# A two-layer transformer block with routed experts: the bridge to the experts as one sequence, routed sums of the last pairs by diagonal matmuls, copies and norms in another order

### What does this kernel compute?

```python
x = x + attn0(ln(x), qk, ov)                      # one head, causal
x = x + xattn0(ln(x), ctx, ctx, mask, ...)        # 16 heads of 16
x = x + ffn0(ln(x), ...)                          # 4 of 16 blocks of 64 per token
x = x + attn1(ln(x), ...)                         # 16 heads, adds ln(x) too
x = x + xattn1(ln(x), ctx, ctx, cell, ...)        # window 64, rotary, norm ahead of the output projection
x = x + moe(ln(x), ...)
...
def moe(x):                                       # 2048 tokens
    shared_out = swiglu(x, ws_gate, ws_up, ws_down)      # inner size 256, every token
    scores = sigmoid(x @ gate_weight.T)                  # 8 experts
    topk_w, topk_idx = top_k(scores, 2)
    topk_w = topk_w / (topk_w.sum(-1) + 1e-20) * 2.5
    return shared_out + sum_over_the_two(topk_w * swiglu_of_expert(x, topk_idx))   # inner size 128
```

### What does the change do?

The bridge is no longer made of units 41 to 45 but written out as one sequence for each engine, and runs the shared expert of pairs 0 to 4 only; that of pairs 5, 6 and 7 runs after the tiles. The two halves of a shared down-projection now accumulate in one PSUM bank, so `X` gets one addition for each pair, not two. For pairs 5 to 7 GpSimd builds 12 diagonal matrices of the tokens' shares while the tiles run, and TensorE adds the routed rows into the same bank with them. Pairs 0 to 4 are all summed by VectorE; GpSimd has no sums left. The hidden activations have 8 buffers (in `mb0` and `mb1`), not 3. In stage 0 the norm of unit `U+2` goes ahead of the residual of unit `U-2` on VectorE. In stages 3 and 4 ScalarE's `part2` (the copies of the turned queries and heads) goes ahead of the second group of exponentials in the second half of a unit. The read-back and the output are issued in another order.

```diff
 BINS = (E - 1) * REGION + (TILES - REGION // P) * P
 WIDE = D + 2
-AHEAD = 6
+AHEAD = 5
 NEG = -1.0e30
...
         nmT = [mask4[:].rearrange("p b s -> p (b s)").bitcast(BF16)[:, r * T:(r + 1) * T] for r in two]
         sg = [t[:].rearrange("p j s -> p (j s)") for t in sh]
-        hm = [t[:].rearrange("p j s -> p (j s)") for t in (pr0[0], pr0[1], pT0[0])]
+        hm = [t[:].rearrange("p b s -> p (b s)").bitcast(F32)[:, r * T:(r + 1) * T] for t in (mb0, mb1) for r in range(4)]
+        diag = Wx[:].rearrange("p i c d -> p (i c d)")
+        diag = [diag[:, i * P:(i + 1) * P] for i in range(2 * TOPE * (PAIRS - AHEAD))]
         bst5 = sb("bst5", [P, 2, 6])
...
         block = stack.enter_context(nc.Block())
 
-        UNITS = 5 * PAIRS + AHEAD
+        UNITS = 5 * PAIRS + 1
         ATT = {1: 0, 3: 1, 4: 2}
...
                 last.then_inc(filled[b], 1)
 
-            def shared_down(p, e):
-                b, n = begin(("pj", "ov")[e], "d", p, e)
-                pe.wait_ge(drained[b], n - 1)
-                pe.wait_ge(*emptied("e", p, e))
-                for j in two:
-                    last = mm(bank[b][:, j * D:(j + 1) * D], hm[(SH * p + e) % 3][:, j * S:(j + 1) * S], Wsd[:, e, :],
-                              start=True, stop=True)
+            def shared_down(p):
+
+                b, n = begin("ov" if p < AHEAD else "pj", "d", p)
+                pe.wait_ge(drained[b], n - 1)
+                if p >= AHEAD:
+                    pe.wait_ge(diag_done, 2 * TOPE * (p - AHEAD + 1))
+                for j in two:
+                    for e in range(SH):
+                        pe.wait_ge(*emptied("e", p, e))
+                        last = mm(bank[b][:, j * D:(j + 1) * D], hm[(SH * p + e) % 8][:, j * S:(j + 1) * S], Wsd[:, e, :],
+                                  start=e == 0, stop=p < AHEAD and e == SH - 1)
+                    if p >= AHEAD:
+                        pe.wait_ge(s_routed[2 * p + j], 16)
+                        for k in range(TOPE):
+                            last = mm(bank[b][:, j * D:(j + 1) * D], diag[2 * TOPE * (p - AHEAD) + TOPE * j + k],
+                                      routed[2 * p + j][:, k, :], start=False, stop=k == TOPE - 1)
                 last.then_inc(filled[b], 1)
...
                     up2(U, 2 * m + 1)
                 elif stage(U) == 5:
-                    (shared_up, shared_down)[m // 2](U - 5 * PAIRS, m % 2)
+                    if m < SH:
+                        shared_up(U - 5 * PAIRS, m)
 
...
                 if stage(U - 1) in (3, 4):
                     turn_heads(U - 1)
-                if U == 43:
-                    totals()
                 if U == FOLD:
...
 
             pe.wait_ge(s_const, 48)
-            for U in range(-3, UNITS + 2):
+            for U in range(-3, UNITS):
                 if U == -1:
...
                 for j in two:
                     half(U, j)
+            shared_up(1, 0)
+            gate(6)
+            rank(5)
+            shared_up(1, 1)
+            shared_down(0)
+            turn5(7)
+            rank(6)
+            shared_up(2, 0)
+            gate(7)
+            shared_up(2, 1)
+            shared_down(1)
+            rank(7)
+            shared_up(3, 0)
+            totals()
+            shared_up(3, 1)
+            shared_down(2)
+            shared_up(4, 0)
+            shared_up(4, 1)
+            shared_down(3)
+            shared_down(4)
             pe.wait_ge(tab_done, 3)
...
                     turn_hidden(t - 1)
             for p in range(AHEAD, PAIRS):
-                shared_up(p, 0)
-                if p > AHEAD:
-                    shared_down(p - 1, 0)
-                    shared_down(p - 1, 1)
-                shared_up(p, 1)
-            shared_down(PAIRS - 1, 0)
-            shared_down(PAIRS - 1, 1)
+                for e in range(SH):
+                    shared_up(p, e)
+            for p in range(AHEAD, PAIRS):
+                shared_down(p)
 
...
                 i = SH * p + e
                 dve.wait_ge(sg_done, i + 1)
-                v.tensor_tensor(hm[i % 3], sg[i % 2], bank[b][:, T:2 * T], ALU.mult).then_inc(drained[b], 1)
-
-            def shared_added(p, e):
-                b, n = spot["d", p, e]
+                v.tensor_tensor(hm[i % 8], sg[i % 2], bank[b][:, T:2 * T], ALU.mult).then_inc(drained[b], 1)
+
+            def shared_added(p):
+                b, n = spot["d", p]
                 dve.wait_ge(filled[b], n)
-                if e:
-                    dve.wait_ge(*emptied("d", p, e - 1))
                 v.tensor_tensor(xp(p), twice(b), xp(p), ALU.add).then_inc(drained[b], 1)
...
             def dense(U, m):
                 if stage(U) == 5:
-                    (shared_gated, shared_added)[m // 2](U - 5 * PAIRS, m % 2)
+                    if m < SH:
+                        shared_gated(U - 5 * PAIRS, m)
 
...
                 if stage(U - 1) == 0:
                     inverse_sums0(U - 1)
+                if stage(U) == 0:
+                    x_norm(U + 2)
                 if stage(U - 2) == 0:
...
                 if late(U, 35) is not None:
                     choose(late(U, 35))
-                if U == 43:
-                    table()
                 if U == FOLD:
...
 
             def alone0(U):
-                if stage(U + 2) in (0, 1, 2, 3):
+                if stage(U + 2) in (0, 1, 2, 3) and stage(U) != 0:
                     x_norm(U + 2)
...
                 for j in two:
                     half(U, j)
+            shared_gated(1, 0)
+            norm5(7)
+            settle(5)
+            choose(6)
+            shared_gated(1, 1)
+            shared_added(0)
+            settle(6)
+            shared_gated(2, 0)
+            choose(7)
+            shared_gated(2, 1)
+            shared_added(1)
+            settle(7)
+            shared_gated(3, 0)
+            table()
+            shared_gated(3, 1)
+            shared_added(2)
+            shared_gated(4, 0)
+            shared_gated(4, 1)
+            shared_added(3)
+            shared_added(4)
             shares()
...
                         routed_added(p, 2 * p + j, k)
 
-            for p in range(AHEAD, PAIRS):
-                shared_gated(p, 0)
-                if p > AHEAD:
-                    shared_added(p - 1, 0)
-                    shared_added(p - 1, 1)
-                shared_gated(p, 1)
-            for p in (1, 3):
-                pair_added(p)
-            shared_added(PAIRS - 1, 0)
-            shared_added(PAIRS - 1, 1)
-            for p in (4, 5, 6, 7):
-                pair_added(p)
+            shared_gated(5, 0)
+            shared_gated(5, 1)
+            shared_gated(6, 0)
+            shared_gated(6, 1)
+            pair_added(0)
+            shared_gated(7, 0)
+            pair_added(1)
+            shared_gated(7, 1)
+            pair_added(2)
+            pair_added(3)
+            shared_added(5)
+            pair_added(4)
+            shared_added(6)
+            shared_added(7)
 
...
                 if attends(Z):
                     copy_out(oT[k][:], "O", Z, k)
+                if j == 1 and f in (3, 4):
+                    part2(U)
                 if f in ATT:
                     exps(U, 4 * j + 1)
                 dense(U, 2 * j)
-                (part0, part2)[j](U)
+                if not (j == 1 and f in (3, 4)):
+                    (part0, part2)[j](U)
                 if f in ATT:
...
                 for j in two:
                     half(U, j)
+            shared_silu(1, 0)
+            gates(6)
+            shared_silu(1, 1)
+            turned5(7)
+            shared_silu(2, 0)
+            gates(7)
+            shared_silu(2, 1)
+            for p in range(3, AHEAD):
+                for e in range(SH):
+                    shared_silu(p, e)
             for t in range(-2, TILES):
...
                 for m in range(4):
                     slot(U, m)
+            inverse(mv5[1], ve5, rstd5[1], mv5_done, ve5_done, rstd5_done, 7)
+            for p in (5, 6, 7):
+                count(p)
+                scatter(p)
+            pool.wait_ge(comb_done, 1)
             for t in range(TILES):
                 tile_scatter(t)
-            pool.wait_ge(comb_done, 1)
-            for p in (0, 2):
-                pool.wait_ge(*emptied("d", p, 1))
-                for b in (2 * p, 2 * p + 1):
-                    pool.wait_ge(s_routed[b], 16)
-                    for k in two:
-                        last = g.tensor_scalar(routed[b][:, k, :], routed[b][:, k, :], comb[:, b, k:k + 1], None, ALU.mult)
-                    last.then_inc(half_added[p], 1)
-                for b in (2 * p, 2 * p + 1):
-                    pool.wait_ge(half_added[p], b % 2 + 1)
-                    g.tensor_tensor(X[:, b, :], X[:, b, :], routed[b][:, 0, :], ALU.add).then_inc(half_added[p], 1)
-                for b in (2 * p, 2 * p + 1):
-                    pool.wait_ge(half_added[p], b % 2 + 3)
```

(15 more changed lines are left out.)

### Where does the old version spend its time?

The page is one execution under the profiler, slowest core; times in us unless marked ns, Lnnn a source line. Parts: engine busy times, 40 slices in busy tenths (PEclk is TensorE's granted clock), DMA queues, the critical chain, the costliest instruction groups (busy, mean ns, idle before and its releaser), DMA issues.

```text
span 840.3 us, 16847 instructions
## 1 busy us (share of the span) xinstructions
PE 762.8 (91%) x6033; PEld 614.4 (73%) x6033; DVE 509.7 (61%) x1386; ACT 423.4 (50%) x1254; POOL 325.7 (39%) x457
## 2 busy tenths in 40 slices
PE   4889999999899989999999999998999869999992
PEld 3777777776687878877777777777777658878871
DVE  3565677767423333147766676676777775656647
ACT  2345676776522222357677656666556655423320
POOL 3232222232214222322323245555577732615546
PEclk9999999999999999999999999999999998999997
DMA  8802234322232235000000012000010010235537
GB/s 321 341 1 70 71 79 121 81 70 71 63 77 71 70 107 102 12 1 3 2 1 2 2 51 77 13 14 2 14 40 26 14 39 13 82 92 164 163 115 268
DMA packets 57424, 61.44 MB, mean 73 GB/s; under 512 B 21280, under 2 KB 48160, under 8 KB 56320
## 3 DMA queue, kind: packets, MB, share of 16 engines
q1 hardware_dynamic: 53936, 51.03, 19.9%
q0 software_dynamic: 3408, 9.34, 3.3%
HBM read 31.10 MB, written 29.27 MB: 72 GB/s over the span
## 4 chain that ended last, share of the span: by engine, by line
PE 70%; ACT 14%; DVE 10%; issue 2%; DMA 1%; POOL 1%; another core or an unknown queue 0%; SPq 0%; DVEq 0%; POOLq 0%; ACTq 0%
PE pj L364 10%; ACT pr L1372 9%; PE pj L357 8%; PE pj L450 8%; PE ov L526 7%; PE sc L513 7%; PE sc L439 6%; PE sc L680 4%; PE sc L654 3%; PE pj L351 3%; PE sc L434 3%; PE ov L461 3%; DVE mx L931 2%; PE ov L694 2%; PE ov L364 2%
## 5 line engine op out<-in xcount | busy, mean ns | idle before, releaser
L1372 ACT ACTIVATE pr<-sc,mx 128x128 f32<-128x128 f32 x768 | 217.0, 412 | 84.6 <-DVE mx L931 84.6
L931 DVE TENSOR_REDUCE mx<-sc 128x4 f32<-128x512 f32 x192 | 119.2, 683 | 41.6 <-PE sc L439 41.5
L450 PE MATMUL pj<-idn,pr 128*128 128x128 f32 x768 | 120.1, 280 | 16.5 <-ACT pr L1372 12.1
L450 PEld LDWEIGHTS pj<-idn,pr 128*128 128x128 f32 x768 | 87.8, 142 | 44.1 <-issue 20.8
L938 DVE COPY pT<-pj 128x512 f32<-128x512 f32 x128 | 87.4, 686 | 39.3 <-PE pj L450 37.0
L1535 POOL TENSOR_SCALAR ve<-mv 128x2 f32<-128x2 f32 x40 | 14.0, 350 | 191.4 <-DVE mv L877 191.1
L1390 ACT ACTIVATE hT<-sc,vecs 128x256 f32<-128x256 f32 x64 | 30.4, 474 | 97.2 <-PE sc L513 97.2
L526 PE MATMUL ov<-W,hT 128*128 128x256 f32 x256 | 60.6, 382 | 4.4 <-DVE X L980 4.4
L513 PE MATMUL sc<-xnT,W 128*128 128x256 f32 x256 | 64.1, 380 | 0.0
L1551 POOL TENSOR_SCALAR kM<-kraw,vecs 128x256 f32<-128x256 f32 x64 | 34.6, 554 | 66.7 <-ACT kraw L1358 66.7
L1358 ACT ACTIVATE pT<-pj 128x512 f32<-128x512 f32 (+1 forms) x72 | 41.3, 574 | 32.3 <-PE pj L450 31.5
(11 more groups left out here) (231 smaller groups left out, 1524.9 us busy)
## 6 DMA issues: line engine op xcount, KB each, us to landing
sorted_x<-more_xT SPq DMA_DIRECT2D x15, 1152.0 KB, 7.4
kM<-sorted_x SPq DMA_DIRECT2D x39, 129.0 KB
cT<-in_ctxT SPq DMA_DIRECT2D x16, 256.0 KB, 3.4
W<-in_w SPq DMA_DIRECT2D x2, 1024.0 KB, 14.0
cT<-in_ctx SPq DMA_DIRECT2D x8, 256.0 KB, 3.0
W<-in_w_gu SPq DMA_DIRECT2D x1, 2048.0 KB, 8.8
hT<-routed_y SPq DMA_DIRECT2D x8, 256.0 KB, 6.1
out_x<-X SPq DMA_DIRECT2D x8, 256.0 KB, 2.2
```

The costliest lines, as they stand in the source:

```text
L450: last = tr(bank[b][:, i * S:(i + 1) * S], pr[n % 4][:, i, :], idn[:])
L931: v.tensor_reduce(mx[n % 4][:], four(b), AX.X, ALU.max, negate=True).then_inc(mx_done, 1)
L1372: last = a(pr[n % 4][:, i, :], bank[b][:, i * S:(i + 1) * S], ACT.Exp, bias=mx[n % 4][:, i:i + 1])
```

### How fast was the old version?

| | before |
|---|---|
| median of three runs (lowest, highest) | 846.22 us (845.53, 846.93) |
| profiled execution | 842.19 us, span 840.3 us |
| PE, busy share of the span | 91% |
| VectorE, ScalarE, GpSimd | 61%, 50%, 39% |
| granted TensorE clock, mean | 0.987 |

### Faster or slower?

The kernel now needs 2.3% less time.

The changed kernel takes 827.31 us, the median of four runs (824.71 to 828.00), against 845.88 us before (845.34 to 846.93). The ratio is 0.9773, with a 95% interval of 0.9749 to 0.9798, so it is 18.6 us faster. The profiled execution took 827.84 us, with a span of 826.0 us; that of before had a span of 840.3 us, so the two traces show 14.3 us of the difference.

A forecast was written before the change was run, and what follows sets the result against it. TensorE was taken to bound the stages up to the expert tiles, with short waits in each unit, and VectorE the tail. Gains of 6, 9, 4 and 3 us sum to 22, less 2 for new waits: 826 us, range 818 to 836.

The forecast's parts named there:

- Stage 0: Stage 0, eight units: VectorE's norm put ahead of the residual recovers most of TensorE's 6.2 us idle time, 6 us.
- most of the idle time back: Stage 0: TensorE, busy 50.79 of 57.00 us, regains 6 of 6.2 us idle, as the norm does not need the residual.
- Stages 3 and 4: ScalarE's copies ahead of exponentials (1.04 us) save 0.4 us in seven stage 3 units, 0.8 us in eight of stage 4.
- Bridge: Before the expert tiles: one pair's shared expert moves to the tail; GpSimd's last scatters then bound the first tile, 4 us.
- Tail: After the tiles: VectorE does 20 additions, not 24, fewer shared ones; GpSimd's chain goes; TensorE adds pair 5's shared expert; 3 us.
- New waits: Loss of 2 us taken off the summed gains, since ScalarE's delayed exponentials are themselves near the chain.
- sentence on a slower outcome: Delayed exponentials hold up probability copies 1.5 us in each of 15 units; diagonals on GpSimd delay twelve scatters; ends at 852 us.

### Why was the prediction right, and where its terms were not?

The forecast was 826 us with a range of 818 to 836, as a sum of four gains and one loss; measured were 827.31 us, from 845.88. The main cause is the one it named first: short pieces on VectorE and ScalarE that stood behind less urgent work while TensorE waited for them. With the two reorderings alone, in the kernel before, the time was 829.71 us, a gain of 16 us (12 to 21 by its interval); with the new bridge, tile loop and tail alone it was 841.81 us. That the sum came within 1.3 us is partly luck: four of its terms came out worse than forecast and two better.

- **Stage 0, said to give 6 us.** The mechanism was right, the size was not: it gives 4.1 us. From the third unit to stage 1 the traces show 45.9 us before and 41.7 us after, and 45.9 us with the norm put back alone. The step that failed is "most of the idle time back", spread over eight units. Only four of the intervals between units shrank, by 1.0 to 1.1 us each (7.1 us to 6.1). The first two, 4.8 and 5.5 us, were not bound by the norm; one stayed at 7.1 us, as VectorE then builds a mask for 2.17 us; the last, into stage 1, stayed at 10.3 us. In the ones that shrank the chain of waits shows nothing but TensorE's own work.
- **Stages 3 and 4, said to give 9 us, 2.8 in stage 3 and 6.4 in stage 4.** The sum is 9.7 us, but the split was wrong. Stage 3 gives 1.03 us, in its last unit; stage 4 gives 8.7 us, 0.9 to 1.05 in each of seven units and 1.5 in the last. What TensorE waited for the copies shows it, first one unit in the middle of stage 3 and one of stage 4 before, then the same two after:

```profile
469.20 1.97 PE L364 MATMUL pj<-Wo,lnbs 128*128 128x256 f32 x8 [0.34 <-ACT lnbs L1358]
645.64 1.99 PE L364 MATMUL pj<-Wx,cT 128*128 128x256 f32 x8 [1.29 <-ACT qT L1358]
```

```profile
467.84 1.97 PE L366 MATMUL pj<-Wo,lnbs 128*128 128x256 f32 x8 [0.34 <-ACT lnbs L1406]
637.01 1.99 PE L366 MATMUL pj<-Wx,cT 128*128 128x256 f32 x8 [0.25 <-ACT qT L1406]
```

  The wait was 1.29 us in the last unit of stage 3 and in the first six of stage 4, and is 0.25 us now. The 1.87 us that the forecast took for stage 4 was that of its seventh unit alone. With the copies moved in stage 3 only, the kernel took 837.72 us, and the wait in stage 4 was 1.29 us again. In stage 3 the value projection keeps TensorE busy ahead of the turned heads, so these are ready only when the exponentials are over anyway. Before, on TensorE and then on ScalarE:

```profile
466.75 1.24 PE L364 MATMUL pj<-Wqkv,xnT 128*128 128x256 f32 x5
467.82 0.60 PE L351 MATMUL pj<-idn,hd 128*128 128x128 f32 x4
...
467.29 1.17 ACT L1372 ACTIVATE pr<-sc,mx 128x128 f32<-128x128 f32 x4
468.46 0.60 ACT L1358 ACTIVATE lnbs<-pj 128x512 f32<-128x512 f32 x1
```

  The heads were turned by 468.42 us and the exponentials over by 468.46, so the wait in the chain had a second path beside it of the same length. After, the copy starts as soon as the heads are turned, and the two come no sooner in the unit. In the last unit of stage 3 and in stage 4 no such projection stands right ahead of the turned heads, and the whole wait came back. ScalarE works in the order of its program; the Trainium skill, "TensorE: Matmul & The Clock Gate", opening table, lists its queue as a strict FIFO. By that the copy could not pass the exponentials by itself, and the trace agrees: with the old order the wait was 1.29 us in every one of these units, and with the new one 0.25 us.
- **Bridge, said to give 4 us.** It gives 2.6 us: 43.33 us to 40.69, and 43.33 us again with only the reorderings made. It was right that the scatters bound it next. The step that failed is when they end: it took them to end when they did before, and they end later. The last pair's scatters began 29.4 us after the bridge's start in both traces with the old bridge, and 30.6 to 31.1 us in the six with the new one, and the first tile started some 10 us behind them. Without the delay the gain would have been some 3.9 us, an estimate from these numbers. Ahead of it VectorE stood still for 2.2 us, for a reason that the profile does not name, before it settled the last pair. All six profiled kernels with the new bridge have such a standstill in it, of 2.2 to 3.6 us, and the two with the old bridge have none. That the delay comes from it was not tried; its length counts for little: with 2.2 us of it the bridge took 40.5 to 40.7 us, with 2.9 us 40.6, with 3.6 us 41.3. The parts of the new bridge (the written-out order, one pair fewer, one addition for a pair) were not tried apart.
- **Tail, said to give 3 us.** It gives 3.9 us by the two traces, 28.63 us to 24.70. Some 0.8 us of this is the clock: in the trace of before it was at half for 3.4 us from 811.8 us on, and with only the reorderings made, where TensorE did this work at its full clock, the same tail took 27.8 us. That leaves 3.1 us, as forecast. With the routed rows of the last three pairs back on VectorE the tail takes 28.1 us and ends in twelve additions of 4.83 us. So TensorE's sums carry it, not the end of GpSimd's.
- **New waits, 2 us taken off, for ScalarE's delayed exponentials.** This step named the wrong engine. The exponentials cost nothing that the traces show: the reordered units are shorter by the whole 1.04 us. The loss is in the tile loop, 66.81 us to 70.15, and 2.9 us of it are the twelve diagonals on GpSimd, 0.62 us each between scatters. The forecast had them only in its sentence on a slower outcome. While they are built the scatters come every 1.87 us, the tiles every 1.63; the four output buffers run full, VectorE waits 1.43 us for a scatter to land and TensorE 1.07 us behind it, and then again 1.86 us behind a standstill of ScalarE. With diagonals of one column the loop takes 67.2 us and both waits are gone. That the standstill is caused by the diagonals is likely and not shown: it went when they did.

The traced terms, 4.1 + 1.0 + 8.7 + 2.6 + 3.9 - 3.3, make 17.0 us against 20 predicted: stage 0, stage 3, bridge and new waits came out 1.3 to 1.9 us worse each, stage 4 and tail 2.3 and 0.9 us better. That the measured 18.6 us are more is partly the clock. The profiled execution of before took 842.19 us and is 3.7 us below its own median. In its stages the clock fell to half only once, near 692 us, just ahead of the bridge, as in every trace; in those of the changed kernel it fell three times. The two further ones cost the changed kernel's trace 2.6 us in the stages 1 and 2, and a trace of those stages without them takes as long as before, 286.6 us. The timed runs of before had more such stretches than its profiled one: 20 of 21 later ones had a mean granted clock of 0.977 to 0.986, where the profiled one had 0.987, and the middle one, 0.981, means some 10 us more at the half clock, an estimate. The four of the changed kernel had 0.992 to 0.996 and its profiled one 0.992. Whether the change itself made the falls rarer was not tried.

### What carries over to other kernels?

When an engine works its program in order, look at each wait of the bounding engine for a short operation queued behind a long one that nobody is waiting for yet, and move the short one ahead; here two such moves gave 16 of 18.6 us by the medians, and 13.8 us by the traces, where the clock counts for less. Before counting the full wait as a gain, look for a second path that ends at the same moment, and count the units one by one. An idle engine in a steady loop is not free: its slack is that of one period, 0.67 us here (a scatter of 0.96 us in 1.63 us), and work of 0.62 us plus its overheads, put into it twelve times, made the period 1.87 us, filled the buffers and stopped the loop.

### What did the runs show of the hardware that was not expected?

TensorE's clock fell to its lower level (1.2 GHz of 2.4) for 3.4 us at a time in the middle of the stages, in six of eight profiled executions, and each such stretch cost 0.9 to 1.7 us. The time ahead of two such falls in the changed kernel, and then the same work before the change, where no fall came (stretch, length, busy time and count of PE, PEld, DVE, ACT and POOL, granted clock, DMA share, GB/s):

```profile
202.60:209.40 6.80, 4.84 (x66) 3.40 (x67) 5.90 (x17) 4.06 (x15) 2.54 (x2) 1.00 0.00 0
257.10:264.00 6.90, 4.87 (x27) 3.85 (x26) 1.91 (x6) 1.82 (x4) 5.05 (x7) 1.00 0.36 94
```

```profile
206.50:213.30 6.80, 4.79 (x66) 3.35 (x67) 5.96 (x17) 4.06 (x15) 2.54 (x2) 1.00 0.00 0
259.40:266.30 6.90, 4.87 (x27) 3.82 (x26) 1.93 (x7) 1.82 (x4) 5.41 (x8) 1.00 0.46 114
```

TensorE was busy 4.84 of 6.80 us and 4.87 of 6.90 us before it fell. In the kernel before it was busy 4.79 of 6.80 us and 4.87 of 6.90 us at the same work, and the clock stayed full. So the same matmuls meet a fall in one execution and none in another. The Trainium skill, "TensorE: Matmul & The Clock Gate", section Terms, puts the penalty at about the throttled time times (1 - K/N), where K/N is the granted share of the clock; for 3.4 us at half rate that makes an estimate of 1.7 us. The trace agrees with 1.7 us for the second of these falls; the first, in the last unit of stage 1, cost 0.9 us.

An engine can stand still for 2 to 4 us with a releaser that the profile cannot name: VectorE for 2.2 us in the new bridge, ScalarE for 3.3 to 3.5 us in the tile loop. In the tile loop TensorE waited 1.9 to 2.0 us behind it at the same place in all four profiled kernels with whole diagonals (in one of them only 1.2 us of ScalarE's idle time has the unnamed releaser, and the 2.4 us ahead of it are put down to TensorE), each time after scatters only 1.27 us apart, with which GpSimd caught up, and never in the four without them. A third one is in all eight executions, old and new: at the end of stage 4 ScalarE stood still for 3.5 to 3.75 us, TensorE was idle for 3.9 to 5.3 us behind it, and meanwhile its clock fell to the lower level, for 6.8 us. Scatters 1.27 us apart went on around every one of these; but the old bridge has such scatters and no standstill. What the engines waited for was not found.
